# First layer of a four-layer graph network moved into the loop of the second and third layers

### What is the reference?

```python
h = maximum(layernorm(x), 0)
wh = h @ W                                      # (64, 128, 256)
s1, s2 = wh @ a1, wh @ a2
e = leaky_relu(s1[:, :, None] + s2[:, None, :], 0.2) * adj
x = x + elu(softmax(e, axis=2) @ wh + beta * wh)
h = maximum(layernorm(x), 0)
x = x + multi_head_attention(h, adj)            # 8 heads of 32
h = maximum(layernorm(x), 0)
x = x + gated_recurrent(h, adj)                 # 3 steps
h = maximum(layernorm(x), 0)
x = x + (adj @ h) @ weight + bias
```

### Which lines change?

The separate stage of the first layer is gone. Its work for one group at a time is a part of each body of the loop that holds the second and third layer, which is now called `graph_layers`: in the body of `start` group g, x of group g+7 is loaded, group g+6 (`fresh`) is normalised, turned and gets its edge products, group g+5 (`mid`) gets its transformed features, softmax and mixing, and group g+4 (`norm`) its ELU and its sum into x. The loop has two more filling bodies (-6 and -5). On TensorE the transformed features stand in the second side place, the mixing in the eighth and the edges in the ninth; they write into banks of `side_ps` instead of PSUM tiles of their own. The transposes of h and of the probabilities, which TensorE made from f32 with the identity, are DMA transposes of f16 parts. The copies of normalised rows use `normed` and `att_rows`, which the second layer uses too, so waits are added for their turns. Mask and row maximum become one instruction per graph, and the ELU's -1 goes into the bias that the second layer adds.

```diff
-def gat_layer(nc, sem, dram, k):
...
-def attention_and_gates(nc, sem, dram, k):
+def graph_layers(nc, sem, dram, k):
...
+        gat, att, gru = Norm("gat"), Norm("att"), Norm("gru")
...
+        h_full = normed[:].rearrange("p b f -> p (b f)")
+        gat_rows = att_rows[:].rearrange("p a c b f -> p a (c b f)")
...
+        edge_ps = side_ps[:, 0, :].rearrange("p (b n) -> p b n", b=GROUP)
+        wide_ps = side_ps[:, 2:4, :].rearrange("p c t -> p (c t)").rearrange("p (b f) -> p b f", b=GROUP)
...
+                self.load = one(g.shift(7))
+                self.fresh = one(g.shift(6))
+                self.mid = one(g.shift(5))
                 self.norm = one(g.shift(4))
...
-            for d in range(-4, 2):
+            for d in range(-6, 2):
                 body(Body(0, d))
-            with eng.Fori(1, (GROUPS - 4) // 2) as pairs:
+            with eng.Fori(1, (GROUPS - 8) // 2) as pairs:
                 body(Body(pairs, 0))
                 body(Body(pairs, 1))
-            for d in range(GROUPS - 4, GROUPS + 2):
+            for d in range(GROUPS - 8, GROUPS + 2):
...
         def _(sp):
+            def turn_fresh(at):
+                sp.wait_ge(gat.rows_lo, at.index + 1)
+                settle(sp, s)
+                if at.from_group(1):
+                    sp.wait_ge(wh_ready, at.index * 2)
+                settle(sp, s)
+                sp.dma_start_transpose(gat_hT[:].rearrange("p a b c n -> p (a b c) n"),
+                                       gat_rows.rearrange("p a t -> p (a t)")).then_inc(gat_hT_in, 16)
+
+            def turn_edges(at):
+                sp.wait_ge(gat_prob_lo, at.index + 1)
+                settle(sp, s)
+                if at.from_group(1):
+                    sp.wait_ge(mixed_in, at.index * 2)
+                settle(sp, s)
+                sp.dma_start_transpose(gat_probT[:].rearrange("p a b n -> p (a b) n"),
+                                       gat_prob[:].rearrange("p a b n -> p (a b n)")).then_inc(gat_probT_in, 16)
...
         def _(dve):
+            def edge_max(at):
+                dve.wait_ge(edge_leak, at.index + 1)
+                dve.tensor_tensor(edge[:], edge[:], edge_ps, ALU.max).then_inc(edge_ready, 1)
+
+            def edge_mask(at):
+                dve.wait_ge(edge_ready, at.index + 1)
+                if at.from_group(1):
+                    dve.wait_ge(edge_exp, at.index)
+                settle(dve, s)
+                for b in range(GROUP):
+                    last = dve.tensor_tensor_reduce(edge[:, b, :], edge[:, b, :], k.mask[:, 0, :], 1.0, -FAR, ALU.mult, ALU.max,
+                                                    row_max[:, b, :])
+                last.then_inc(edge_masked, 1)
+                dve.wait_ge(edge_masked, at.index + 1)
+                dve.tensor_scalar(row_max[:], row_max[:], -1.0, None, ALU.mult).then_inc(max_ready, 1)
+
+            def edge_total(at):
+                dve.wait_ge(edge_exp, at.index + 1)
+                dve.reduce_sum(row_sum[:], edge[:], AX).then_inc(sum_ready, 1)
+                dve.wait_ge(sum_ready, at.index + 1)
+                if at.from_group(1):
+                    dve.wait_ge(y_ready, at.index * GROUP)
+                dve.reciprocal(gat_inv[:], row_sum[:]).then_inc(gat_inv_ready, 1)
+
+            def wh_low(at):
+                for i in range(2):
+                    part = slice(2 * i, 2 * i + 2)
+                    dve.wait_ge(beta_ready, at.index * 2 + i + 1)
+                    dve.tensor_tensor(wh[:, LO, part, :], wide_ps[:, part, :], wh[:, HI, part, :], ALU.subtract).then_inc(wh_lo, 1)
+
+            def layer_out(at):
+                dve.wait_ge(gat_inv_ready, at.index + 1)
+                settle(dve, s)
+                for b in range(GROUP):
+                    if b % 2 == 0:
+                        dve.wait_ge(mixed_in, at.index * 2 + b // 2 + 1)
+                        settle(dve, s)
+                    dve.scalar_tensor_tensor(y[:, b, :], wide_ps[:, b, :], gat_inv[:, b:b + 1], y[:, b, :],
+                                             ALU.mult, ALU.add).then_inc(y_ready, 1)
+                dve.wait_ge(y_ready, (at.index + 1) * GROUP)
+                settle(dve, s)
+                xg = k.x[:, group(at.index), :]
+                dve.scalar_tensor_tensor(xg, y[:], 0.0, xg, ALU.max, ALU.add).then_inc(x_relu, 1)
...
             def body(now):
+                if now.mid:
+                    edge_max(now.mid)
...
                 others(now, 0)
+                if now.mid:
+                    wh_low(now.mid)
+                    edge_mask(now.mid)
                 renorm(now, 0)
+                if now.fresh:
+                    fresh_stats(now.fresh)
...
                 others(now, 2)
+                if now.mid:
+                    edge_total(now.mid)
...
                 if now.norm:
+                    dve.wait_ge(gat_done, now.norm.index + 1)
+                    settle(dve, s)
                     for b in range(GROUP):
                         stats(att, now.norm, b)
                     moments(att, now.norm)
...
                 others(now, 3)
+                if now.mid:
+                    layer_out(now.mid)
                 if now.norm:
+                    if now.fresh:
+                        dve.wait_ge(gat.rows_lo, now.fresh.index + 1)
                     if now.norm.from_group(4):
                         dve.wait_ge(gru.rows_lo, (now.norm.index - 3) * CHUNKS)
                     normalise(att, now.norm)
...
         def _(pool):
+            def fresh_low(at):
+                pool.wait_ge(gat.rows_hi, at.index + 1)
+                pool.tensor_tensor(gat_rows[:, LO, :], h_full, gat_rows[:, HI, :], ALU.subtract).then_inc(gat.rows_lo, 1)
+
+            def edge_low(at):
+                pool.wait_ge(gat_prob_hi, at.index + 1)
+                pool.tensor_tensor(gat_prob[:, LO], edge[:], gat_prob[:, HI], ALU.subtract).then_inc(gat_prob_lo, 1)
+
+            def add_layer(at):
+                pool.wait_ge(y_exp, at.index + 1)
+                settle(pool, s)
+                xg = k.x[:, group(at.index), :]
+                pool.tensor_tensor(xg, xg, y[:], ALU.add).then_inc(gat_done, 1)
...
             def body(now):
                 if now.before[0]:
                     change(now.before[0])
+                if now.norm:
+                    add_layer(now.norm)
...
                 if now.before[1]:
                     change(now.before[1])
+                if now.fresh:
+                    fresh_rstd(now.fresh)
...
                     prob_low(now.scored(1))
+                if now.mid:
+                    edge_low(now.mid)
...
                     h_low(now.before[2])
+                if now.fresh:
+                    fresh_low(now.fresh)
...
         def _(act):
+            def edge_leaky(at):
+                act.wait_ge(edge_sum, at.index + 1)
+                if at.from_group(1):
+                    act.wait_ge(gat_prob_lo, at.index)
+                    act.wait_ge(sum_ready, at.index)
+                settle(act, s)
+                act.activation(edge[:], edge_ps, ACT.Identity, scale=LEAK).then_inc(edge_leak, 1)
+
+            def edge_exponential(at):
+                act.wait_ge(max_ready, at.index + 1)
+                for b in range(GROUP):
+                    last = act.activation(edge[:, b, :], edge[:, b, :], ACT.Exp, bias=row_max[:, b, :])
+                last.then_inc(edge_exp, 1)
+
+            def edge_high(at):
+                act.wait_ge(edge_exp, at.index + 1)
+                if at.from_group(1):
+                    act.wait_ge(gat_probT_in, at.index * 16)
+                act.copy(gat_prob[:, HI], edge[:]).then_inc(gat_prob_hi, 1)
+
+            def fresh_rows(at):
+                act.wait_ge(gat.rstd_step, (at.index + 1) * 4)
+                settle(act, s)
+                for b in range(GROUP):
+                    act.activation(h_full[:, b * FEATURES:(b + 1) * FEATURES],
+                                   k.x[:, graph(at.index, b), :].rearrange("p a f -> p (a f)"), ACT.Relu,
+                                   scale=gat.rstd[:, b:b + 1], bias=neg_mean[:, b:b + 1]).then_inc(gat_full, 1)
+
+            def fresh_high(at):
+                act.wait_ge(gat_full, (at.index + 1) * GROUP)
+                settle(act, s)
+                act.copy(gat_rows[:, HI, :], h_full).then_inc(gat.rows_hi, 1)
+
+            def wh_high(at):
+                if at.from_group(1):
+                    act.wait_ge(mixed_in, at.index * 2)
+                    act.wait_ge(gat_done, at.index)
+                    settle(act, s)
+                for i in range(2):
+                    part = slice(2 * i, 2 * i + 2)
+                    act.wait_ge(wh_ready, at.index * 2 + i + 1)
+                    act.copy(wh[:, HI, part, :], wide_ps[:, part, :]).then_inc(wh_hi, 1)
+                    act.activation(y[:, part, :], wide_ps[:, part, :], ACT.Identity, scale=k.beta[:, 0:1]).then_inc(beta_ready, 1)
+
+            def layer_exp(at):
```

(150 more changed lines are left out.)

269 lines of the change are left out of this document (2 added, 267 removed).

### Where does the old version spend its time?

One profiled execution on the slowest core, in us unless ns is written; L12 is line 12 of the kernel. 1 busy time (PEld: TensorE's weight loads), 2 busy tenths in 40 slices (PEclk: granted clock), 3 DMA queues, 4 the chain that ended last, 5 costly groups with the idle time before them and its releaser, 6 DMA issues. The chain is left out here.

```text
span 1493.2 us, 30740 instructions
## 1 busy us (share of the span) xinstructions
PE 1196.5 (80%) x10406; PEld 707.0 (47%) x10406; DVE 1031.8 (69%) x2806; ACT 872.3 (58%) x1771; POOL 838.6 (56%) x779
## 2 busy tenths in 40 slices
PE   0777772555798989999898999989898999995476
PEld 0555551233454555455455545545554554542465
DVE  6788984456658686685768668576776655542897
ACT  1676772444575666657566665757566574442574
POOL 3365663144555666555566655566665566442585
PEclk9998996766999999999999999999999999998799
DMA  4420000244364434534433453443345443110022
GB/s 141 133 71 0 0 1 15 46 75 83 57 100 75 68 65 79 83 65 82 79 65 64 80 82 65 82 79 65 64 79 92 69 68 68 29 29 15 29 97 101
DMA packets 322419, 98.44 MB, mean 66 GB/s; under 512 B 301936, under 2 KB 322160, under 8 KB 322288
## 3 DMA queue, kind: packets, MB, share of 16 engines
q1 hardware_dynamic: 322288, 96.70, 34.1%
HBM read 12.79 MB, written 8.39 MB: 14 GB/s over the span
## 5 line engine op out<-in xcount | busy, mean ns | idle before, releaser
L61 PE MATMUL mid_gate_ps<-mid_aT,w_split 128*128 128x512 f16 x1152 | 261.9, 380 | 28.0 <-ACT mid_r L1163 27.5
L1052 POOL TENSOR_TENSOR mid_rh<-mid_r,mid_rh 128x512 f16<-128x512 f32 x96 | 109.6, 1162 | 140.9 <-ACT mid_rh L1169 140.9
L61 PEld LDWEIGHTS mid_gate_ps<-mid_aT,w_split 128*128 128x128 f16 x1152 | 107.9, 98 | 167.9 <-ACT mid_r L1163 42.5
L916 DVE CUSTOM_DVE_ANT_0 mid_score<-mid_side_ps,mask_bias 128x128 f32<-128x128 f32 x512 | 114.2, 285 | 89.6 <-PE mid_side_ps L1381 66.9
L1074 POOL TENSOR_TENSOR mid_prob<-mid_score,mid_prob 128x512 f16<-128x512 f32 x128 | 153.2, 1217 | 25.5 <-ACT mid_prob L1203 25.5
L1194 ACT ACTIVATE mid_score<-mid_score,mid_row_min 128x128 f32<-128x128 f32 x512 | 160.5, 391 | 11.2 <-DVE mid_row_min L916 11.1
L1041 POOL TENSOR_TENSOR mid_new<-mid_new,mid_h 128x512 f32<-128x512 f32 x96 | 121.7, 1280 | 46.6 <-ACT mid_new L1148 46.0
L1046 POOL TENSOR_TENSOR mid_hT<-mid_h,mid_hT 128x512 f16<-128x512 f32 x64 | 72.7, 1157 | 133.7 <-ACT mid_hT L1158 133.7
L61 PE MATMUL mid_a_ps<-mid_aT,w_split 128*128 128x512 f16 x576 | 134.1, 383 | 11.5 <-DVE x_res L905 11.5
L61 PE MATMUL mid_a_ps<-mid_rh,w_split 128*128 128x512 f16 x576 | 132.3, 379 | 4.3 <-POOL mid_rh L1052 4.3
L61 PE MATMUL mid_gate_ps<-mid_hT,w_split 128*128 128x512 f16 x576 | 133.9, 383 | 0.0
(11 more groups left out here) (145 smaller groups left out, 2679.6 us busy)
## 6 DMA issues: line engine op xcount, KB each, us to landing
x_res<-in_x SPq DMA_DIRECT2D x16, 512.0 KB, 3.8
out<-x_res SPq DMA_DIRECT2D x16, 512.0 KB, 2.9
raw_weights<-in_weights SPq DMA_DIRECT2D x1, 3328.0 KB, 15.0
mid_probT<-mid_prob SPq DMA_TRANSPOSE x64, 4.6
mid_mixedT<-mid_mixed_split SPq DMA_TRANSPOSE x64, 2.5
rows<-in_rows SPq DMA_DIRECT2D x1, 512.0 KB, 4.1
mid_rows<-mid_hT SPq DMA_TRANSPOSE x32, 5.1
raw_weights<-in_weights SPq DMA_DIRECT2D x1, 256.0 KB, 2.8
```

What stands on the lines that cost most here:

```text
L61: last = pe.matmul(out, stationary(a, c), moving(b, c), start=start and c == 0 and n == 0, stop=stop and c == chunks - 1 and n == len(PART ...
L916: last = dve.tensor_tensor_reduce(score[x.parity][:, 4 * h + i, :], side_ps[:, i, nodes(h)], k.mask_bias[:, 0, :], -scale, FAR, ALU.add, A ...
L1052: pool.tensor_tensor(rh[:, LO, c, :], r[:, c, :], rh[:, HI, c, :], ALU.subtract).then_inc(rh_lo, 1)
```

### How fast was the old version?

| | us |
|---|---|
| measured, median of 3 runs (1495.73 to 1499.22) | 1495.74 |
| profiled execution, its own time | 1495.08 |
| profiled execution, span | 1493.2 |
| TensorE busy (PE) | 1196.5 (80%) |
| VectorE busy (DVE) | 1031.8 (69%) |
| ScalarE busy (ACT) | 872.3 (58%) |
| GpSimd busy (POOL) | 838.6 (56%) |

### What was predicted before the run?

TensorE, busy 92%, was taken to bound the loop. From 1496 us, minus 212 for the stage, plus 88 for eleven full bodies and 88 for the filling, it forecast 1460 us, range 1418 to 1520.

### Did it help?

Run time went down by 1.4%.

| | before | after |
|---|---|---|
| measured, median (us) | 1497.48 (4 runs, 1495.73 to 1499.89) | 1477.11 (4 runs, 1473.21 to 1480.62) |
| profiled execution, its own time / span (us) | 1495.08 / 1493.2 | 1476.57 / 1474.7 |
| TensorE, VectorE, ScalarE, GpSimd busy | 80, 69, 58, 56% | 81, 68, 59, 58% |

The ratio is 0.9862 (95% interval 0.9831 to 0.9893): 1.4% faster, some 20 us. The forecast was 1460 us.

A forecast was written before the change was run, and what follows sets the result against it.

The forecast's parts named there:

- The term that was removed: First layer's separate stage ahead of the loop, from about 37 to 249 us: its removal saves 212 us.
- The filling: Loop's start, five groups: 68 us for two new bodies and the norm-only one, about 7 us for each next three; 88 us.
- The full bodies: Eleven already full loop bodies (groups 5 to 15): 8 us each for the layer's products on TensorE, 88 us.
- Longer queues on the other engines: In full bodies: queues on other engines lengthen too, so hardly any products fit TensorE's 4 to 5 idle us; no separate size.
- That TensorE, busy 92%, sets the length of a body: In the loop behind the stage: TensorE binds a body of 62 us; VectorE, ScalarE and GpSimd stand at 71, 63, 61%.
- The strongest way to the other side: In the loop: shared tiles and side banks force ordered waits; full body +14 us, filling +110, 1548 us; slower given 0.20.

The follow-up runs named there:

- the fused kernel: The changed kernel itself, the first layer's separate stage moved into the loop of the second and third layer, against the kernel before; 1477.1 us, ratio 0.9862.

### Why was the prediction right in direction and too low by 17 us?

**The main cause of the outcome.** The layer as a stage of its own cost 212 us: without the layer the kernel takes 1286.2 us (one run), with the stage 1498.3. Inside the loop it costs 191 us (1477.1 - 1286.2), because there it runs beside other groups' work but lengthens the filling of the pipeline by 85 us (to the third layer's first norm) and the loop behind it by 106 us; a full body, that is a pass with all parts of the pipeline at work, takes 74.2 instead of 65.0 us. The gain is the small difference of these two, about 20 us or 1.4%. It is about as large as what f32 transposes on TensorE would cost here: with twelve of them per group added to the fused kernel, as many as the stage had, it took 1499.7 us, the time of before.

**The term that was removed: right.** Said: the stage takes 37 to 249 us and costs all of it, 212 us. Measured with the layer left out: 212 us. No part of the stage's length was needed anyway.

**The filling: right in sum, by luck.** Said: 68 us for the two new bodies and the one that held only a norm, and 20 us for the next three, 88 us. The trace has 58.8 us from the layer's first norm to the second layer's first norm (37.7 to 96.5 us), and 30.2 us more than before from there to the third layer's first norm: 89 us. The two parts were off by 9 and 10 us, in opposite directions, and only so does the sum agree.

**The full bodies: the step that failed.** Said: 8 us for each of eleven bodies, namely 7.8 us of matmuls that hardly fit into TensorE's 4 to 5 idle us. Measured: 104 us over the loop, 9.2 us in each of the eight full bodies that were read. The mis-sized term is this one, 104 us where 88 were said, 16 us of the 17. The matmuls were sized well (7.6 us busy per group). Longer queues on the other engines were named only as a reason why the matmuls would not fit into idle time; they got no time of their own in the sum. The trace has it: TensorE was idle 6.0 instead of 5.0 us per body, and its other work took 0.7 us longer at a granted clock of 0.97 instead of 1.00.

**Why they grew was only half right too.** That TensorE, busy 92%, sets the length of a body held for work added: twelve transposes, 1.5 us of TensorE per body, made a body 2.0 us longer. It did not hold for work taken away: with two thirds of the layer's products left out TensorE had 4.2 us less in a body and the body became 1.5 us shorter; the rest turned into waits for ScalarE and VectorE. A piece that holds no TensorE work at all counted for more. With the ELU's negative part left out (two ScalarE passes and one GpSimd add, the same matmuls) a body became 3.2 us shorter and the kernel 40.7 us faster; with only the GpSimd add of 2.35 us left out, 2.6 us and 31.4 us. With two thirds of the products and the negative part left out together a body took 69.5 us, which is 74.2 less the two savings. So a busy share of 92% did not mean that TensorE's work alone set the body.

**The path of the add.** It stands near the head of GpSimd's list. There VectorE writes the low rows (the low f16 parts of the third layer's normalised rows), then updates the state of a running group, and the last transposes on TensorE wait for that update. The low rows took 0.69 us each in the kernel before, 1.39 us in the fused kernel, 1.05 us without the add, and again 0.69 us without the ELU's whole negative part. TensorE's wait behind them was 2.3 us in six of the eight full bodies of the fused kernel, 0.4 us without the add, and none without the negative part. In one body compared instruction by instruction with and without the add, VectorE's low rows were 0.89 us longer (the first of them beside the add) and its first step of the update 0.96 us longer (beside the GpSimd work that the add had pushed back); together that is the 1.85 us by which the wait was longer. TensorE's clock was at half for 3.4 us right behind this wait, and over the full bodies the granted clock rises from 0.97 to 0.99 without the add. Of the 2.6 us per body that leaving it out brings, 1.3 are idle time of TensorE and 1.3 are busy time of the same matmuls. That the add is the cause is shown by leaving it out. It does not act through what waits for its result: in the full bodies no instruction stood idle for it. That VectorE's instructions get longer because GpSimd works beside them is read from the trace. On the mechanism, the Trainium skill ("SBUF — State Buffer", section "Who interferes with whom") says that a VectorE instruction with two SBUF inputs contends with a GpSimd instruction that reads SBUF; the low rows have two such inputs, and their 0.69 us before the change and 1.39 us in the fused kernel agree.

**The range.** The strongest way to the other side was named (engines that wait for one another in order, a full body longer by 14 us). It went this way, but the body grew by 9.2 us where 8 were said and not by 14, and the time stayed inside 1418 to 1520 us.

What stays open: with two thirds of the products and the ELU's negative part left out a body was still 4.5 us above 65.0, of which the products that were left explain some 2 us (62.3 us of TensorE instead of 60.0). Which of the layer's other instructions hold the rest was not tried.

### What carries over to other kernels?

When a stage is folded into a loop that looks bound by one engine, price its work on all engines at the place in the body where it goes: here 2.4 us on GpSimd at the head of the body cost 2.6 us per body, while 4.2 us of matmuls taken away gave back only 1.5. Here 92% busy foretold that added work would be paid in full, and not that removed work would come back. And compare with the kernel without the stage at all: it showed that 212 us out and 191 us in left one tenth of the stage as gain, so that less than 2 us per full body decided the sign.

### What did the hardware show that was not expected?

A wait of TensorE of 2.3 us in a body in which it is busy over 90% was followed by 3.4 us at half clock. Six of the eight full bodies after have this wait before the last transposes (13.6 us in total), and the other two have waits of 3.0 and 4.1 us before the gates. Over these bodies the granted clock was 0.97, before 1.00; between the levels 1.2 and 2.4 GHz that is some 36 us of 593 at the lower one, and TensorE's unchanged work took 0.7 us longer per body. The length of one wait does not tell it alone. In the ten full bodies of before TensorE waited 1.9 us before the gates in six of them, and up to 2.2 us elsewhere, with the clock at 1.00 over the stretch. One short piece of it was at half clock (window; busy us PE, PEld, DVE, ACT, POOL; PEclk; DMA share; GB/s), and in the 14 us ahead of that piece no wait of TensorE was longer than 1.2 us:

```profile
740.30:743.80 3.50, 3.50 (x10) 1.28 (x9) 1.13 (x4) 2.98 (x9) 1.38 (x2) 0.51 1.06 152
```
